# A two-layer transformer kernel: first load, modulation and statistics in one stage, and four reorderings elsewhere

## The diff under test

The load of x moves into the first modulation's stage, with the weights ahead of it and x in eight chunks whose moments are taken as they land. The modulation computes 4 of 12 columns and 2 of 3 row blocks, and ScalarE takes the rows out of PSUM. The local transformer's output stage absorbs the second modulation, and GpSimd no longer adds there. In local attention GpSimd's tables go ahead of the low part of the output, TensorE's query projection goes ahead of the first scores, and the calls of ScalarE and VectorE change places. The second attention's first two query chunks are loaded in the projections' stage. In the choice of tokens, the two products leave GpSimd for VectorE and ScalarE, and each 1024-wide comparison becomes eight of 128 with a per-partition scalar, with four buffers in place of two and no hardware loop.

```diff
+MODULATION = "c_in", "w_in", "silu", "rep", "col_mm", "row_mm", "col_ev", "row_ev", "dve"
...
+def modulation_on_tensor(pe, m, b, s):
+
+    pe.wait_ge(s["w_in"], 16)
+    pe.wait_ge(s["silu"], 1)
+    for j in range(2 * KD):
+        for k in range(KD):
+            mm = pe.matmul(m.ps[:, 0, j:j + 1], b.w[:, k, j * P:(j + 1) * P], b.ccol[:, k:k + 1], start=(k == 0), stop=(k == KD - 1))
+    mm.then_inc(s["col_mm"], 1)
+    pe.wait_ge(s["rep"], 1)
+    for j in range(1, 3):
+        for k in range(KD):
+            mm = pe.matmul(m.ps[:, j, :], b.crep[:, k, :], b.w[:, k, j * 512:(j + 1) * 512], start=(k == 0), stop=(k == KD - 1))
+    mm.then_inc(s["row_mm"], 1)
+
+def rows_on_scalar(act, m, s):
+    act.wait_ge(s["row_mm"], 1)
+    act.copy(m.modb[:, 2:6, :].rearrange("p i d -> p (i d)"), m.ps[:, 1:3, :].rearrange("p b e -> p (b e)")).then_inc(s["row_ev"], 1)
...
+def gates_on_vector(dve, m, b, s):
+
+    gates = m.modb[:, 2:6:3, :]
+    dve.wait_ge(s["col_mm"], 1)
+    dve.tensor_copy(m.modc[:, :], m.ps[:, 0, 0:2 * KD]).then_inc(s["col_ev"], 1)
+    dve.wait_ge(s["col_ev"], 1)
+    dve.tensor_scalar(m.modc[:, KD:], m.modc[:, KD:], 1.0, None, ALU.add).then_inc(s["dve"], 1)
+    dve.wait_ge(s["row_ev"], 1)
+    dve.tensor_scalar(m.modb[:, 4, :], m.modb[:, 4, :], 1.0, None, ALU.add).then_inc(s["dve"], 1)
+    dve.tensor_scalar(b.sign[:, :, :], gates, 0.0, 2.0, ALU.is_ge, ALU.mult).then_inc(s["dve"], 1)
+    dve.scalar_tensor_tensor(b.size[:, :, :], gates, -1.0, gates, ALU.mult, ALU.max).then_inc(s["dve"], 1)
+    dve.wait_ge(s["dve"], 4)
+    dve.tensor_scalar(b.size[:, :, :], b.size[:, :, :], 0.25, None, ALU.max).then_inc(s["dve"], 1)
+    dve.wait_ge(s["dve"], 5)
+    dve.scalar_tensor_tensor(gates, b.sign[:, :, :], -1.0, b.size[:, :, :], ALU.add, ALU.mult)
+
+def halves_of_chunk(dve, m, s, c):
+    for t in range(c * TPC, (c + 1) * TPC):
+        n = dve.bn_stats(m.six[:, t, :], m.x[:, t, :])
+    n.then_inc(s["six"], 1)
+
+EARLY_CHUNKS = 6
+STATISTICS_PARTS = slice(0, EARLY_CHUNKS * TPC), slice(EARLY_CHUNKS * TPC, TILES)
...
+def powers_of_parts(pool, m, s):
+    for n, part in enumerate(STATISTICS_PARTS):
+        pool.wait_ge(s["var"], n + 1)
+        pool.tensor_tensor(m.rstd[:, part], m.rstd[:, part], m.minus_half[:, part], ALU.pow).then_inc(s["rstd"], 1)
...
+                load_modulation(sp, b, s, c, wmod)
+                for n in range(CHUNKS):
+                    sp.dma_start(m.x[:, n * TPC:(n + 1) * TPC, :],
+                                 x[n * CHUNK:(n + 1) * CHUNK, :].rearrange("(t p) d -> p t d", p=P)).then_inc(s[f"x_{n}"], 16)
...
+                replicate_on_vector(dve, b, s)
+                for n in range(BEFORE_GATES):
+                    halves(n)
+                gates_on_vector(dve, m, b, s)
+                for n in range(BEFORE_GATES, EARLY_CHUNKS):
+                    halves(n)
+                statistics_of_part(dve, m, b, s, 0)
+                for n in range(EARLY_CHUNKS, CHUNKS):
+                    halves(n)
+                statistics_of_part(dve, m, b, s, 1)
...
-def transformer_output(nc, m):
-
-    ON_GPSIMD = 5
-    with stage(nc, "y1", "gated", "x") as (block, s):
-
-        def add(eng, c):
-            eng.wait_ge(s["gated"], c + 1)
-            x = m.x[:, bass.ts(c, TPC), :]
-            eng.tensor_tensor(x, x, m.y[:, bass.ts(c, TPC), :], ALU.add).then_inc(s["x"], 1)
-
-        @block.vector
-        def _(dve):
-            with dve.Fori(0, CHUNKS) as c:
-                y = m.y[:, bass.ts(c, TPC), :]
-                dve.tensor_tensor(y, y, m.modb[:, 5:6, :].broadcast_to([P, TPC, D]), ALU.mult).then_inc(s["gated"], 1)
-            with dve.Fori(ON_GPSIMD, CHUNKS) as c:
-                add(dve, c)
-
-        @block.gpsimd
-        def _(pool):
-            with pool.Fori(0, ON_GPSIMD) as c:
-                add(pool, c)
+def transformer_output_and_modulation(nc, m, masks, c, wmod):
+
+    with ExitStack() as ctx:
+        b = modulation_buffers(nc, ctx, "y1")
+        with stage(nc, "y1", "gated", "x", "consts", *MODULATION, *STATISTICS) as (block, s):
+
+            @block.sync
+            def _(sp):
+                load_modulation(sp, b, s, c, wmod)
+
+            @block.scalar
+            def _(act):
+                silu_on_scalar(act, b, s)
+                act.wait_ge(s["gated"], CHUNKS)
+                rows_on_scalar(act, m, s)
+
+            @block.tensor
+            def _(pe):
+                modulation_on_tensor(pe, m, b, s)
+
+            @block.vector
+            def _(dve):
+
+                def add(n):
+                    tiles = slice(n * TPC, (n + 1) * TPC)
+                    x, y = m.x[:, tiles, :], m.y[:, tiles, :]
+                    dve.tensor_tensor(y, y, m.modb[:, 5:6, :].broadcast_to([P, TPC, D]), ALU.mult).then_inc(s["gated"], 1)
+                    dve.wait_ge(s["gated"], n + 1)
+                    dve.tensor_tensor(x, x, y, ALU.add).then_inc(s["x"], 1)
+
+                def halves(n):
+                    dve.wait_ge(s["x"], n + 1)
+                    halves_of_chunk(dve, m, s, n)
+
+                add(0)
+                replicate_on_vector(dve, b, s)
+                for n in range(1, CHUNKS):
+                    add(n)
+                    halves(n - 1)
+                    if n == EARLY_CHUNKS:
+                        statistics_of_part(dve, m, b, s, 0)
+                halves(CHUNKS - 1)
+                statistics_of_part(dve, m, b, s, 1)
+                gates_on_vector(dve, m, b, s)
+
+            @block.gpsimd
+            def _(pool):
+                attention1_constants(pool, masks, s["consts"])
+                powers_of_parts(pool, m, s)
...
@@ -865,10 +958,10 @@
                 def step(i):
                     if exists(i + 3):
                         normalise(i + 3)
+                    if exists(i + 4):
+                        tables(i + 4)
                     if exists(i - 1):
                         low_o(i - 1)
-                    if exists(i + 4):
-                        tables(i + 4)
                     if exists(i + 5) and i + 5 and (i + 5) % RING == 0:
                         edge(i + 5)
                     if exists(i + 6):
@@ -972,10 +1065,10 @@
                 def step(i):
                     if exists(i + 2):
                         find(i + 2, 0)
+                    if exists(i + 4):
+                        project_q(i + 4)
                     if exists(i):
                         score(i, 0)
-                    if exists(i + 4):
-                        project_q(i + 4)
                     if exists(i + 2):
                         find(i + 2, 1)
                     if exists(i + 4):
@@ -1047,24 +1140,24 @@
                     act.copy(y_parts[:, w % 2, 0, :], m.y[:, w, :]).then_inc(s["y_high"], 1)
 
                 def step(i):
+                    if exists(i + 1) and i + 1:
+                        queries_for_before(i + 1)
                     if exists(i):
                         soften(i, 0)
-                    if exists(i + 2) and i + 2:
-                        queries_for_before(i + 2)
-                    if exists(i - 1):
-                        high_o(i - 1)
                     if exists(i + 3):
                         high(i + 3)
                     if exists(i + 4):
                         square(i + 4)
+                    if exists(i - 1):
+                        high_o(i - 1)
+                    if exists(i + 1):
+                        take_v(i + 1)
                     if exists(i + 3) and i + 3:
                         keys_before(i + 3)
-                    if exists(i + 1):
-                        take_v(i + 1)
+                    if exists(i):
+                        soften(i, 1)
                     if exists(i + 7):
                         high_y(i + 7)
-                    if exists(i):
-                        soften(i, 1)
 
                 run(step)
 
@@ -1153,9 +1246,10 @@
                         divide(i, 0)
                     if exists(i + 4):
                         sums(i + 4)
+                    if exists(i - 2):
+                        halves(i - 2)
                     if exists(i - 1):
                         residual(i - 1)
-                        halves(i - 1)
 
                 run(step)
 
...
+def load_queries(sp, m, b, place, loaded):
+
+    j = CHUNK_ORDER[place]
+    for half in range(2):
+        for n, part in enumerate((0, 0, 1)):
+            row = half * ROWS + n * L1_DH
+            sp.dma_start(b.q[row:row + L1_DH, place % 2, :, :],
+                         m.qk[0, part, :, j * CHUNK:(j + 1) * CHUNK]
+                         .rearrange("(d pair two) t -> two d pair t", d=L1_DH, two=2)[half]).then_inc(loaded, 16)
...
+                    for place in range(2):
+                        if c == CHUNK_ORDER[place] + 2:
+                            for n in range(KD):
+                                need(sp, parts_out[n], 16 * STORES * (CHUNK_ORDER[place] + 1))
```

(122 more changed lines are left out.)

71 lines of the change are left out of this document (38 added, 33 removed).

## The computation

```python
x = L0_attn_X
mod = (_silu(L0_c) @ L0_wmod).reshape(L0_c.shape[0], 6, 1, -1)
sa, ca, ga, sb, cb, gb = (mod[:, 0], ..., mod[:, 5])
ga = (2 * (ga >= 0) - 1) * jnp.maximum(jnp.abs(ga), 0.25)
gb = (2 * (gb >= 0) - 1) * jnp.maximum(jnp.abs(gb), 0.25)
h = _layernorm(x, axis=-1) * (1 + ca) + sa
x = x + ga * _L0_attn_ref(h, ...)
h = _layernorm(x, axis=-1) * (1 + cb) + sb
x = x + gb * _L0_ffn_ref(h, ...)       # two layers of local attention (window 128, 8 heads of 64) and a gated MLP
# the same once more for layer 1:
x = x + ga * _L1_attn_ref(h, ...)      # rotary, causal, 16 heads of 16
x = x + gb * _L1_ffn_ref(h, ...)       # top-k choice of tokens by each expert, expert MLP, weighted sum
```

## The kernel as it stood

| what | us |
|---|---|
| median of three runs (4652.28 to 4654.65) | 4652.69 |
| the profiled execution, its own time | 4651.4 |
| its span | 4649.8 |
| TensorE busy | 3990.6 (86%) |
| VectorE busy | 3415.0 (73%) |
| ScalarE busy | 2530.9 (54%) |
| GpSimd busy | 1182.0 (25%) |
| mean granted TensorE clock, share of full speed | 0.927 |

### Its profile

The page is one execution under the profiler, slowest core; times in us unless marked ns, Lnnn a source line. Parts: engine busy times, 40 slices in busy tenths (PEclk is TensorE's granted clock), DMA queues, the critical chain, the costliest instruction groups (busy, mean ns, idle before and its releaser), DMA issues. The chain is left out here.

```text
span 4649.8 us, 98758 instructions
## 1 busy us (share of the span) xinstructions
PE 3990.6 (86%) x39612; PEld 2306.0 (50%) x39612; DVE 3415.0 (73%) x5521; ACT 2530.9 (54%) x3374; POOL 1182.0 (25%) x881
## 2 busy tenths in 40 slices
PE   7999999499969789978875999999999999726995
PEld 4788888255545445554543322332333333614664
DVE  4677778688865478865587899999989886575544
ACT  2566666455534345534323667787888887203652
POOL 1000000577840178841141000000000000312554
PEclk9999999699989889999977999999999999757998
DMA  1000000223320023220045000000000000203443
GB/s 58 1 1 1 1 1 1 58 50 56 50 60 0 9 51 55 50 54 20 0 108 94 13 11 4 11 4 3 11 3 11 4 12 8 77 0 108 95 100 95
DMA packets 289596, 157.03 MB, mean 34 GB/s; under 512 B 214704, under 2 KB 281220, under 8 KB 289156
## 3 DMA queue, kind: packets, MB, share of 16 engines
q1 hardware_dynamic: 250612, 100.68, 10.8%
q0 software_dynamic: 13440, 20.98, 2.5%
q10 hardware_dynamic: 25136, 29.64, 2.0%
HBM read 72.72 MB, written 33.55 MB: 23 GB/s over the span
## 5 line engine op out<-in xcount | busy, mean ns | idle before, releaser
L2010 DVE TENSOR_REDUCE s_tops<-ps 128x2 f32<-128x1024 f32 (+3 forms) x1152 | 1250.7, 1131 | 153.9 <-PE ps L1896 113.8
L1979 ACT ACTIVATE s_weights<-ps 128x1024 f32<-128x1024 f32 (+3 forms) x1152 | 1093.7, 953 | 344.1 <-PE ps L1909 190.1
L1931 PE MATMUL ps<-s_weights,v_flat 128*32 128x256 f32 (+1 forms) x8704 | 691.2, 389 | 7.6 <-ACT s_o_t L1985 6.2
L1890 PE MATMUL ps<-keys,s_q 48*128 48x512 f16 (+3 forms) x2304 | 433.9, 374 | 56.2 <-DVE s_tops L2010 25.9
L1909 PE MATMUL ps<-s_q,keys 50*128 50x512 f16 (+3 forms) x2304 | 433.8, 373 | 49.3 <-DVE s_tops L2010 33.2
L428 PE MATMUL ps<-a_qt,a_kt 128*128 128x256 f16 x3072 | 373.6, 273 | 3.8 <-POOL s_ones L412 3.8
L2046 POOL CAST s_shift<-s_minus_top 128x16 f16<-128x16 f32 x32 | 6.3, 198 | 1438.5 <-DVE s_minus_top L2017 1438.5
L1909 PEld LDWEIGHTS ps<-s_q,keys 50*128 50x128 f16 x2304 | 112.1, 93 | 513.6 <-issue 247.1
L929 PE MATMUL ps<-la_wqkv,la_yt 128*128 128x512 f16 x1152 | 287.8, 397 | 68.7 <-DMA la_yt<-la_y_parts 61.2
L1008 ACT ACTIVATE w_all<-ps 128x1024 f32<-128x1024 f32 x124 | 127.6, 1029 | 389.8 <-PE ps L919 389.8
L428 PEld LDWEIGHTS ps<-a_qt,a_kt 128*128 128x128 f16 x3072 | 300.0, 98 | 39.5 <-POOL s_ones L412 4.2
(11 more groups left out here) (353 smaller groups left out, 7629.6 us busy)
## 6 DMA issues: line engine op xcount, KB each, us to landing
ex_w_whole<-in_L_ffn_w_dram ACTq DMA_DIRECT2D x16, 1024.0 KB, 7.2
qk_parts<-a_parts SPq DMA_DIRECT2D x64, 128.0 KB, 2.4
keys<-qk_parts SPq DMA_DIRECT2D x48, 128.0 KB, 4.8
s_q<-qk_parts SPq DMA_DIRECT2D x48, 128.0 KB, 4.4
w_all<-in_L_ffn_wqkv_dram SPq DMA_DIRECT2D x3, 1536.0 KB, 6.4
x<-in_x_dram SPq DMA_DIRECT2D x4, 1024.0 KB, 9.5
a_table<-in_rope_dram POOLq DMA_DIRECT2D x8, 512.0 KB, 5.5
heads_out<-s_o_now SPq DMA_DIRECT2D x32, 128.0 KB, 1.9
```

Of the source, the lines that this page charges most:

```text
L1890: mm = pe.matmul(m.ps[:, bank, 0:width], b.q[rows(half, KEY_PARTS * L1_DH), place % 2, pair, t * P:(t + 1) * P], m.keys[rows(half, KEY_PAR ...
L1931: mm = pe.matmul(m.ps[h * QUAD:(h + 1) * QUAD, OUT, begin:end], m.v_flat[:, first:first + QUAD], weights[:, a % 2, h, begin:end], start=(k ...
L1979: act.activation(weights[:, a % 2, 2 * pair:2 * pair + 2, skip:CHUNK], m.ps[:, bank:end + 1, skip:CHUNK], ACT.Exp).then_inc(s["exp"], 1)
L2010: dve.tensor_reduce(tops[:, u % 2, :, i % 2, t, c], m.ps[:, bank:end + 1, 0:width], AX.X, ALU.max).then_inc(s["max"], 1)
```

## Timing with the edit

The changed kernel takes 4552.19 us (median of four runs, 4548.29 to 4555.76), the kernel before took 4653.67 us in the same session (4652.28 to 4658.84).

A forecast was written before the change was run, and what follows sets the result against it. The kernel was taken as stages with barriers between them, each priced by the engine that sets its end. Terms of 17.5 + 15.5 + 8 + 14 + 12 = 67 us off 4652.7 gave 4586 us, range 4560 to 4612.

The forecast's parts named there:

- local attention: Local attention's 64 windows: early tables end a 0.8 us wait, most becoming a wait for transposed queries; 0.2 a window, 12 us.
- Load and first modulation: First stage: weights first, x in chunks behind, leave one chunk's moments and a short power, ending about 27.5; 17.5 us less.
- Output stage and second modulation: Local transformer's output stage: VectorE's product without GpSimd beside it takes about 1.2 us a chunk, not 2.49; 15.5 us less.
- Early queries: Second attention: issuing its first query loads, 7.63 us ahead of keys and first shifts, moves into the projections; about 8 us.
- Choice of tokens: Expert token choice: casts without GpSimd's products save 6 us, 256 small comparisons at 0.18 us some 8 us; 14 together.
- The named way to be slower: Choice of tokens and local attention: comparisons at 0.3 us, ScalarE's new order costing 1.5 a window; about 4724 us, chance 0.02.

## Afterwards

### Why the prediction was right in its direction and wrong in its size

The forecast was 4586 us, 67 us less; measured were 4552.19, 101.5 us less, outside the range.

**Main cause of the measured outcome.** The largest single part comes from the order of work in local attention: with the old orders put back on all four engines the changed kernel took 4594.8 us, 42.6 more than with the new ones, and with the new orders alone the kernel before went from 4656.4 to 4618.6. The rest, about 61 us, is the other parts of the change together. In the two traces load and modulation give 15.7 us and the output stage with the second modulation 18.1, each by overlapping what stood in a row, the early query load 9.9, and the products and the one-hot loop 19.5; small losses elsewhere come off that. These shares are read from the traces; no run takes these parts one by one.

**The step that failed: local attention, 12 us forecast, 41.2 measured.** The prediction saw that the late rotary tables make TensorE wait 0.8 us a window for the attention output, and held that most of this would become a wait for the transposed queries instead, leaving 0.2 us a window. It gave the other three new orders of the stage nothing. Both halves of the step missed:

- *That most of the freed wait comes back.* In the first local attention the wait for the output fell from 23.5 to 8.4 us and the wait for the queries rose only from 26.0 to 29.2. That a wait shows in a third of the windows said nothing of how early the transfers land in the others. With the tables early and ScalarE's new order, and TensorE's as it was, 6.2 of the 15.1 freed us went into other waits, and the stage was 9.4 us shorter: 0.3 us a window, where 0.2 was forecast. The kernel took 4633.4 us against 4651.9.
- *That TensorE's own order is worth nothing.* The query projection put ahead of the first scores gave another 18 us on top of that (4633.4 to 4615.5 us), and this is the larger part of what the term lacks. In the first local attention TensorE's wait ahead of the shift rows (the product that subtracts each query's largest score, ahead of the scores) went from 5.4 to 0.2 us, and its busy time fell from 412.2 to 407.9 for the same products; the same stretch of them took 4.02 us in place of 4.23.

**The orders do not add one by one.** With the tables early and all else as before the kernel took 4647.7 us against 4656.4, 9 us less. By its size alone that is within the 12 us of the forecast, but for another reason: GpSimd's work then ran beside VectorE's shift instruction (8 largest scores a partition, negated), which grew from 170 to 600 ns in the mean. With ScalarE's rounding of the attention output moved behind its squares as well, the shift was back at 171 ns and the kernel at 4640.8 against 4657.0. The new order of TensorE with the early tables but without ScalarE's gained nothing (4659.1 us against 4657.0), and all the new orders without the early tables cost 102 us (4758.2 against 4656.4).

**Load and first modulation: right, 1.8 us too high.** The forecast was that weights and x land together at 22.5 us and that one chunk's moments and a short power remain, to 27.5: 17.5 us less. 15.7 came. The last of x landed at about 19.4 us, but VectorE, busy with the gates, had three chunks' moments left at 21.0. GpSimd's powers were taken for short; those of 24 and 8 columns took 5.83 us together and ran to 29.3, 2.4 us after VectorE's last statistic.

**Output stage and second modulation: right, 2.6 us too low.** Eight chunks of product, sum and moments were taken at 30 us and gates and statistics at 7, 15.5 us less in all; 18.1 were measured. A chunk's product took 1.22 us once GpSimd left, as taken, and a chunk 3.7 us; gates and statistics took about 5 in place of 7.

**Early queries: right.** Moving the first query loads into the projections was priced at 8 us; the stretch up to the first scores became 9.9 us shorter, and the second attention itself 4.1.

**Choice of tokens: products right, loop mis-sized.** Taking two products from GpSimd was priced at 6 us and gave 6.4: the cast that had taken 5.46 us beside GpSimd took 0.28. The loop of comparisons was priced at 8 us (its own figures, 55.4 less 46, leave 9.4) and gave 13.1. The term was the small comparison, put at 0.18 us without a row to work it out from, and measured at 0.162 from one start to the next; 256 of them make 41.4 us. Eight of them (1.30 us) are slower than the wide one they replace (1.22 us), so it is not the smaller comparison that gains but the 16.3 us that VectorE had waited for TensorE. Whether the four buffers without the loop over experts would gain as much with the wide comparison was not tried.

**The named way to be slower** was small comparisons at 0.3 us each and a query copy ahead of the scores that costs 1.5 us a window. Neither came. The comparisons took 0.162 us, and no wait of TensorE for the copy shows in the first local attention after the change.

**Given back.** The second gated MLP of the local transformer took 2.4 us more; TensorE's busy time in it went from 199.0 to 201.3 us, at a granted clock of 0.96 in place of 0.97, and why the clock was lower was not looked into. The experts' scores and thresholds took 1.8 us more, of which 1.0 is VectorE's first instruction there, which waits 2.0 us for GpSimd's constants where it had waited 1.0. The first attention took 1.0 more, for no cause found.

### What to carry to other kernels

Where several engines run a window's work in program order, price the orders together, and give each moved call a term of its own, TensorE's too: a call moved early on one engine changes what runs beside what, and which call stands behind which on the next; here GpSimd's order alone gave 9 us, the other three without it cost 102, and all four gave 38. A wait that shows in a third of the windows does not say that the transfer is late in the rest; the slack of the windows without a wait is not in the view of waits, and has to be taken from landing times or bounded widely. When a kernel replaces a wide instruction by small ones and gains, look at the idle time before them first: the gain may be in the buffers.

### What the runs showed of the hardware

- A VectorE instruction of 8 elements a partition took 170 ns, and 600 ns in the mean of 15 windows (848 at most) when GpSimd's product of 1.17 us had been moved beside it. The other way about, a GpSimd product of 128 elements took 1.52 us beside a VectorE product with two SBUF inputs and 0.46 us without.
- TensorE's groups of products followed each other at another distance when their order changed. Find, shift rows, scores, projection, find took 4.23 us from the first start to the next group's, and find, projection, shift rows, scores, find 4.02 us, with the same instructions. Find (the product that looks for each query's largest score) and scores are products of 64 rows, the query projection and the shift rows of 128. From the scores to a find the starts are 0.67 us apart, from the scores to the projection 0.76; from the projection to the shift rows 1.31, from the projection to a find 1.41. So each of the two changes between 64 and 128 rows that the new order saves went with 0.1 us. That the change of rows is the cause is argued from these starts, not tested by itself.
- With TensorE waiting 66.0 us in place of 23.5 for the attention output, over a stage of 550 us, its granted clock in that stage was 0.90 in place of 0.94, and the same 5774 products took 427.5 us in place of 412.8. That the waiting lowered the clock is not shown by itself.
- A comparison of 128 bf16 elements with a per-partition scalar starts every 0.162 us on VectorE, though each is 0.245 us long in the trace.
